# A four-layer graph network: the order of work inside the loops of layers 0 and 1

## What was changed

In layer 0's loop VectorE makes the messages and the counts before the node pass's `p1_second` rather than after it; ScalarE does both node-pass steps after the edge steps; TensorE runs sums, product, Gram, node product. In layer 1's loop VectorE updates the edge rows first, and takes the degrees of the next group a turn ahead; ScalarE starts the turn with the edge rows' squares and sums (`s1_norm`), then `p1_first`; TensorE runs Gram, sums, node product, product. No arithmetic is added or left out.

```diff
@@ -799,15 +799,21 @@
             each_group(pe, loop_b)
             def agg_and_p1(n, w):
 
+                def next_rows(q, i, u):
+                    p1_mm(q + ((n + 1) * EG + 2), i + ((n + 1) * (EG // 2) + 1), u)
+
                 def body(q, i, u, more):
+                    if n == 1:
+                        p1_gram(q + (n + 1) * EG)
                     agg_sums(n, q)
-                    if more:
-                        p1_mm(q + ((n + 1) * EG + 2), i + ((n + 1) * (EG // 2) + 1), u)
+                    if n == 1 and more:
+                        next_rows(q, i, u)
                     agg_product(n, q, w)
-                    if more:
-                        p1_gram(q + ((n + 1) * EG + 1))
+                    if n == 0:
+                        p1_gram(q + (n + 1) * EG)
+                        if more:
+                            next_rows(q, i, u)
                 p1_mm((n + 1) * EG + 1, (n + 1) * (EG // 2), 1)
-                p1_gram((n + 1) * EG)
                 each_group(pe, body)
 
 
@@ -1093,16 +1099,15 @@
             A(NS[:, :], RR, ACT.Sqrt).then_inc(ns_sq.sem, 1)
             ns_ready.passed(act)
             def loop_c(q, i, u, more):
-                if more:
-                    p1_second(q + (EG + 1), i + (EG // 2 + u), 1 - u)
                 agg_sums(0, q)
                 if more:
 
                     wait(act, ag["cnt"], ag["cnt"].done(q))
                     agg_eq(0, q + 1)
-                if more:
+                agg_rows(0, q, i, u)
+                if more:
+                    p1_second(q + (EG + 1), i + (EG // 2 + u), 1 - u)
                     p1_first(q + (EG + 2), u)
-                agg_rows(0, q, i, u)
 
 
             agg_eq(0, 0)
@@ -1130,23 +1135,20 @@
                 A(SD3, SS3, ACT.Sqrt, bias=eps_ln[:, 0:1], scale=1.0 / D).then_inc(s1["sqrt"].sem, 1)
 
             def loop_d(q, i, u, more):
-                if more:
-                    p1_second(q + (2 * EG + 1), i + (EG + u), 1 - u)
+                s1_norm(q)
+                p1_first(q + (2 * EG + 1), 1 - u)
+                if more:
                     s1_degree(q + 1)
                 agg_sums(1, q)
                 if more:
-                    p1_first(q + (2 * EG + 2), u)
+                    agg_eq(1, q + 1)
+                    p1_second(q + (2 * EG + 1), i + (EG + u), 1 - u)
                 agg_rows(1, q, i, u)
-                if more:
-                    agg_eq(1, q + 1)
-                    s1_norm(q + 1)
 
 
             p1_second(2 * EG, EG, 0)
             s1_degree(0)
-            p1_first(2 * EG + 1, 1)
             agg_eq(1, 0)
-            s1_norm(0)
             each_group(act, loop_d)
             def s2_first(q):
                 wait(act, s2["r"], s2["r"].prev(q))
@@ -1600,7 +1602,6 @@
             with dve.Fori(0, EG // 2) as i:
                 for u in (0, 1):
                     q = i * 2 + u
-                    p1_this(1, q, i, u)
                     wait(dve, ag["mmT"], ag["mmT"].prev(q))
                     for k in range(G):
                         last = ts(scratch(M)[:, k, :], row(Z, q, k), col(NS, q, k), None, ALU.mult)
@@ -1608,35 +1609,45 @@
                     wait(dve, ag_st[u], i * 16)
                     wait(dve, ag["eqf"], ag["eqf"].done(q))
                     dve.tensor_reduce(PT[:, u, :, D], scratch(EQF), axis=AX.X, op=ALU.add).then_inc(ag["cnt"].sem, 1)
+                    p1_this(1, q, i, u)
                     p1_next(1, q, u)
             boundary(0, CW)
-            with dve.Fori(0, EG // 2) as i:
-                for u in (0, 1):
-                    q = i * 2 + u
-                    wait(dve, gathered[u], i * (16 * G) + (2 * 8 * G * EG + 16 * G))
-                    ts(CS, GS[:, u, :, D], 1.0, None, ALU.max).then_inc(s1["c"].sem, 1)
-                    wait(dve, s1["c"], s1["c"].done(q))
-                    hold(dve)
-                    dve.reciprocal(RC[:, span(q)], CS).then_inc(s1["rc"].sem, 1)
-                    p1_this(2, q, i, u)
-                    wait(dve, s1["nd"], s1["nd"].done(q))
-                    for k in range(G):
-                        last = stt(out=row(YS, q, k), in0=GS[:, u, k, 0:D], scalar=col(ND, q, k), in1=row(YS, q, k),
-                                   op0=ALU.mult, op1=ALU.add)
-                    last.then_inc(s1["y"].sem, 1)
-                    p1_next(2, q, u)
-                    wait(dve, ag["m"], ag["m"].prev(q + EG))
-                    invert(s1["r"], q, R3, SD3, s1["sqrt"])
-                    wait(dve, s1["r"], s1["r"].done(q))
-                    tt(RW, R3, NS[:, span(q)], ALU.mult).then_inc(s1["rw"].sem, 1)
-                    wait(dve, s1["rw"], s1["rw"].done(q))
-                    for k in range(G):
-                        last = ts(scratch(M)[:, k, :], row(YS, q, k), RW[:, k:k + 1], None, ALU.mult)
-                    last.then_inc(ag["m"].sem, 1)
-                    wait(dve, ag["m"], ag["m"].done(q + EG))
-                    for k in range(G):
-                        last = ts(row(YS, q, k), row(YS, q, k), R3[:, k:k + 1], None, ALU.mult)
-                    last.then_inc(s1["x1"].sem, 1)
+            def s1_degree(q, i, u):
+                wait(dve, gathered[u], i * (16 * G) + (2 * 8 * G * EG + 16 * G))
+                ts(CS, GS[:, u, :, D], 1.0, None, ALU.max).then_inc(s1["c"].sem, 1)
+                wait(dve, s1["c"], s1["c"].done(q))
+                hold(dve)
+                dve.reciprocal(RC[:, span(q)], CS).then_inc(s1["rc"].sem, 1)
+
+            def loop_d(q, i, u, more):
+                wait(dve, s1["nd"], s1["nd"].done(q))
+                hold(dve)
+                for k in range(G):
+                    last = stt(out=row(YS, q, k), in0=GS[:, u, k, 0:D], scalar=col(ND, q, k), in1=row(YS, q, k),
+                               op0=ALU.mult, op1=ALU.add)
+                last.then_inc(s1["y"].sem, 1)
+                if more:
+                    s1_degree(q + 1, i + u, 1 - u)
+                p1_this(2, q, i, u)
+                wait(dve, ag["m"], ag["m"].prev(q + EG))
+                invert(s1["r"], q, R3, SD3, s1["sqrt"])
+                wait(dve, s1["r"], s1["r"].done(q))
+                hold(dve)
+                tt(RW, R3, NS[:, span(q)], ALU.mult).then_inc(s1["rw"].sem, 1)
+                wait(dve, s1["rw"], s1["rw"].done(q))
+                hold(dve)
+                for k in range(G):
+                    last = ts(scratch(M)[:, k, :], row(YS, q, k), RW[:, k:k + 1], None, ALU.mult)
+                last.then_inc(ag["m"].sem, 1)
+                p1_next(2, q, u)
+                wait(dve, ag["m"], ag["m"].done(q + EG))
+                hold(dve)
+                for k in range(G):
+                    last = ts(row(YS, q, k), row(YS, q, k), R3[:, k:k + 1], None, ALU.mult)
+                last.then_inc(s1["x1"].sem, 1)
+
+            s1_degree(0, 0, 0)
+            each_group(dve, loop_d)
             boundary(1, D)
 
             def moments(st_bn, rows_, n):
```

## The program it belongs to

```python
# layer 0: GraphConv, norm 'both', then a linear layer over [aggregate, x]
norm_src = rsqrt(max(segment_sum(ones, src), 1)); norm_dst = rsqrt(max(segment_sum(ones, dst), 1))
h   = (x * norm_src[:, None]) @ W_conv
agg = segment_sum(h[src], dst) * norm_dst[:, None] + b_conv
x   = _layernorm(x + concatenate([agg, x], 1) @ W_aggr + b_aggr)
# layer 1: GraphConv, norm 'both', relu
h   = x * norm_src[:, None]
agg = segment_sum(h[src], dst) * norm_dst[:, None]
x   = _layernorm(x + relu(agg @ weight + bias))
# layers 2 and 3 follow (batch normalisations over all nodes; weighted aggregation)
```

## Where the time went without the edit

| | before |
|---|---|
| time, median of 3 runs | 2056.48 us (2054.91 to 2057.22) |
| profiled execution: its time, its span | 2053.78 us, 2052.1 us |
| busy: PE, DVE, ACT, POOL | 66%, 60%, 52%, 40% |
| layer 0's 14 turns, one `tensor_reduce` (L1610) in each | first starts at 335.9, last at 473.9 us |
| layer 1's 14 turns: scaling to messages (L1634) | first starts at 513.1, last at 717.6 us |

### Profiler output for the unedited kernel

One profiled execution on the slowest core, in us unless ns is written; L12 is line 12 of the kernel. 1 busy time (PEld: TensorE's weight loads), 2 busy tenths in 40 slices (PEclk: granted clock), 3 DMA queues, 4 the chain that ended last, 5 costly groups with the idle time before them and its releaser, 6 DMA issues.

```text
span 2052.1 us, 33675 instructions
## 1 busy us (share of the span) xinstructions
PE 1349.8 (66%) x7732; PEld 1084.8 (53%) x7732; DVE 1237.7 (60%) x4754; ACT 1072.8 (52%) x4475; POOL 828.0 (40%) x856
## 2 busy tenths in 40 slices
PE   3775657674666636766555554766789999998430
PEld 2443546663566534554454443544677778787420
DVE  5664777773676638885666662222547677776760
ACT  1332445663666624554454541223777677777980
POOL 4774771003544234554433304554012333332676
PEclk9896677996678768887676766889899999999565
DMA  3112443444776536562434337998127745545221
GB/s 81 46 46 85 146 135 105 130 136 103 106 120 110 124 72 140 121 133 81 131 101 134 107 100 142 171 170 165 63 89 262 262 149 156 153 151 152 84 87 39
DMA packets 224280, 250.60 MB, mean 122 GB/s; under 512 B 21353, under 2 KB 178166, under 8 KB 224234
## 3 DMA queue, kind: packets, MB, share of 16 engines
q1 hardware_dynamic: 202154, 212.28, 33.0%
q0 software_dynamic: 22080, 37.82, 15.7%
HBM read 145.88 MB, written 105.40 MB: 122 GB/s over the span
## 4 chain that ended last, share of the span: by engine, by line
PE 25%; DVE 10%; issue 8%; ACT 7%; DMA 7%; POOL 6%; DVEq 0%; ACTq 0%; POOLq 0%; SPq 0%
DMA GS<-sums,IX 5%; POOL out L665 3%; PE pX L946 3%; PE pZ L946 3%; POOL GS L572 3%; PE acc L938 2%; PE pY L938 2%; PE pY L867 2%; DVE WK L1660 2%; ACT WK L1286 1%; ACT WK L1018 1%; PE pZ L823 1%; PE pX L947 1%; PE pZ L947 1%; DMA WK<-sums 1%
## 5 line engine op out<-in xcount | busy, mean ns | idle before, releaser
L572 POOL DMA_INDIRECT GS<-sums,IX x294 | 286.9, 976 | 117.4 <-issue 85.8
L572 POOL DMA_INDIRECT GS<-in_x,IX x196 | 193.2, 986 | 75.9 <-issue 52.5
L742 PE MATMUL acc<-XM 128*128 128x129 f32 x784 | 130.1, 332 | 133.7 <-DVE XM L1562 133.7
L640 POOL TENSOR_TENSOR GS<-WK,pn 128x896 f32<-128x896 f32 x56 | 113.6, 2029 | 235.3 <-ACT pn L1333 235.3
L742 PEld LDWEIGHTS acc<-XM 128*128 128x128 f32 x784 | 118.7, 238 | 148.6 <-DVE XM L1562 148.6
L1018 ACT ACTIVATE WK<-WK 128x128 f32<-128x128 f32 x490 | 144.0, 295 | 48.1 <-DVE WK L1544 43.6
L1018 ACT ACTIVATE WK<-pX 128x128 f32<-128x128 f32 x350 | 91.0, 291 | 88.9 <-PE pX L736 54.4
L736 PEld LDWEIGHTS pX<-wM,WK 128*128 128x128 f32 x700 | 113.2, 253 | 25.8 <-issue 25.8
L736 PE MATMUL pX<-wM,WK 128*128 128x128 f32 x700 | 124.9, 349 | 0.0
L665 POOL DMA_INDIRECT out<-YS,OUTI x98 | 103.6, 1057 | 50.6 <-issue 28.3
L602 POOL DMA_INDIRECT sums<-LR,REPI x4 | 4.0, 1007 | 287.3 <-issue 172.0
(11 more groups left out here) (362 smaller groups left out, 4100.8 us busy)
## 6 DMA issues: line engine op xcount, KB each, us to landing
WK<-x_dram SPq DMA_DIRECT2D x60, 448.0 KB, 4.0
WK<-in_xT SPq DMA_DIRECT2D x58, 448.0 KB
x_dram<-WK SPq DMA_DIRECT2D x56, 448.0 KB, 5.3
out<-GS SPq DMA_DIRECT2D x56, 448.0 KB, 3.2
sums<-PT SPq DMA_DIRECT2D x42, 448.0 KB, 3.4
WK<-sums SPq DMA_DIRECT2D x28, 448.0 KB, 6.7
sums<-PT SPq DMA_DIRECT2D x14, 462.0 KB, 4.2
XM<-sums SPq DMA_DIRECT2D x14, 462.0 KB, 5.0
```

The lines of the kernel that those rows point to most:

```text
L572: pool.indirect_dma_start(GS[:, u, k, 0:width], None, rows_of, bass.IndirectOffsetOnAxis(ap=IX[:, u, k:k + 1], axis=0)).then_inc(gathered[ ...
L640: pool.tensor_tensor(GS[:, u, :, 0:D], scratch(10 + u), pn[:, u, 4, :].unsqueeze(2).broadcast_to([P, G, D]), ALU.mult)\
L742: last = mm(acc[:, 0, 0:D + 1], XM[:, k, 0:D], XM[:, k, 0:D + 1], start=False, stop=False, skip_group_check=True)
```

## Expected

Each loop was taken as bound by a ring of steps across engines, not by one engine. Savings of 13 us in layer 0 and 21 in layer 1, less 3 for start-up, gave 31 us less: 2026 us, between 2009 and 2048.

## Measured

The edit saved 1.3% of the run time.

The changed kernel took 2030.49 us (2028.85 to 2036.78, 4 runs) against 2056.85 us (2054.91 to 2058.41, 4 runs) of the kernel before: a ratio of 0.9867, 95% interval 0.9844 to 0.989. The profiled execution of the change has a span of 2027.4 us, that of before 2052.1 us.

A forecast was written before the change was run, and what follows sets the result against it.

The forecast's parts named there:

- the wait for the edge rows' squares: Layer 1's loop: VectorE waited about 2 us a turn for squares that stood last in ScalarE's turn and now come first.
- 13 for layer 0: Layer 0's loop: a turn falls from 10.65 to about 9.7 us, 13 us less over 14 turns.
- 21 for layer 1's turns: Layer 1's loop: 1.5 us less a turn, 21 us in all, from 15.7 us a turn on average.
- the start of layer 1: Start of layer 1's loop: gives back some 3 us, as one node step is no longer made ahead.
- VectorE's wait for the squares: Layer 0's loop: VectorE stands still 2.8 to 2.9 us a turn; 2.56 us of messages and counts go there.
- a ring: Layer 0's loop: node product 2.31, squares 2.35, copy 0.90, product 1.80, Gram 1.83, handovers 0.5: about 9.7 us a turn.
- the threat named as the strongest way to a slower kernel: Layer 0's loop: clock falls to half, turn about 15.6 us, total about 2110 us; chance of slower by over 0.2%: 0.09.
- the full-clock figure of 12.5 us a turn: Layer 1's loop: the turn left at full clock, from squares through messages, sums, copies and node squares to the rows' copy.
- four products at the low clock: Layer 1's loop: TensorE's four products, some 15 to 16 us, hold a turn at the low clock either way.
- the forecast's 14.3 us: Layer 1's loop before the change: the time of a turn where the clock was high, against 15.7 us on average.
- the forecast's ring: Layer 1's loop: squares 2.5, reciprocal and product 0.7, messages 1.5, sums 1.8, copies 1.8, node squares 2.6, rows' copy 1.4.

## Afterwards

### Why the prediction was right, and which terms were off

**The main cause of the gain is the new order in layer 1's loop, where VectorE no longer waits for ScalarE's squares.** Before, it lost 55.6 us there in 13 turns; after, it lost 33.0 us (22.2 to a new wait for the gather, 10.8 to the node rows' second squares), and the 13 turns became 21.7 us shorter, 15.6 to 14.0 us each. With layer 1's change alone the kernel was 0.9927 times the kernel before (about 15 us), with layer 0's alone 0.9965 times (about 7 us), with both 0.9867 times (26.4 us). The gains are local: layers 2 and 3 take the same time before and after. Within layer 1 no run moves the squares alone, so that they are the part of the new order that pays is read from the waits. The forecast named only the wait for the edge rows' squares, 27.4 us; the other 28.2 us were a wait for the node rows' first squares, which it did not mention and which went with it.

**The total, forecast 2026 us in 2009 to 2048, measured 2030.5: right in direction and size.** The forecast added up 13 us for layer 0, 21 for layer 1's turns, and took off 3 for the start of layer 1: 31 us. In the traces the two layers gave 22.5 us (5.9 and 16.6), and 2.3 us more came from code ahead of them that the change does not touch, which is chance. Layer 0 was counted 4 to 7 us too high and the start of layer 1 2 us too cheap, both in the same direction; layer 1's turns came within 1 us.

**Layer 0: forecast 13 us less, measured 6 to 9 us less.** The mechanism was right: moving 2.56 us of messages and counts into VectorE's wait for the squares leaves a ring, that is a closed chain of steps that each release the next, through node product, ScalarE's squares, copy, product and Gram. VectorE's wait did shrink, from 37.3 to 30.6 us over the loop. The mis-sized term is the turn, forecast at 9.7 us and measured at 10.2 (10.0 in four other runs with the same loop, 10.6 before). It was priced at full clock, where a turn in fact takes 9.3 to 9.4 us; but the granted clock fell from 0.98 to 0.88, because in the new order TensorE stands still for 1.9 to 2.3 us a turn ahead of the weight product, where the longest standstill had been 1.3 us. With seven products whose results nothing uses put into that standstill the clock was 0.98 again, a turn took 9.3 us, and the stretch fell by a further 12 to 15 us. So the threat named as the strongest way to a slower kernel, TensorE in the ring and a falling clock, was real; only it came for about a quarter of the time (a mean of 0.88 between 1 and 0.5), not for all of it. The Trainium skill, "TensorE: Matmul & The Clock Gate", section "A second HAM failure mode: psum-queue depth-cycling", describes a clock that swings between its two levels when the engine idles briefly and often between groups of products. This trace agrees in kind: the weight product took 1.80 us in one turn and 2.70 us in the next, with standstills of about 2 us ahead of both. That it was the standstill and not the denser work is shown by the filling, which adds work and brings the clock back.

**Layer 1: forecast 1.5 us a turn less, 21 us; measured 1.7 us a turn, 21.7 us.** The new order was worth what was counted for it. The discount from the full-clock figure of 12.5 us a turn was right in size and its reason only in part: not four products at the low clock (15 to 16 us) held a turn, but in the turns read the Gram products took 3.38 us, behind a standstill of 4 us, and the sums behind them 2.7, while the other products ran at full clock; the granted clock was 0.76 before and after. Nor was the forecast's 14.3 us wholly a turn at the high clock: the sums took 3.15 us in it. What the forecast did not see is a second ring. The new order takes the next group's degrees (edge counts that arrive with the gathered rows) right behind the update of the edge rows, so VectorE waits for the next gather with most of its turn still ahead. The update that frees a gather's buffer ends, the gather lands 16.4 us later (copy of the indices at 575.64 us, degrees at 592.05), and 11.5 us of VectorE's work follow to the next update: 27.9 us over two turns, 13.95 a turn, against a measured 14.0. Steps that follow one another round a turn add up to that turn in any case, so this sum only shows where the ring runs; the runs show whether it holds the turn. The ring through ScalarE and TensorE, with those two products slow, has 13.7 to 13.8 us, the turn that is left once the gather is out of it, so the two lie on top of each other. With the degrees taken behind the messages alone the turn was 13.8 us, with ten filling products ahead of the Gram products alone 13.7 us, with both 12.5 us, the figure that the forecast's ring gave for full clock.

**Starting up layer 1: forecast 3 us given back, measured 5.0.** The first messages come 31.0 us behind the boundary sum instead of 26.1. The reason given was that one node step is no longer made ahead, and the runs speak against it: VectorE waits 6.5 us for the second gather at the degrees, and with the degrees later that start took 23.7 us, 2.3 less than before the change. So this term had the right sign, 2 us too little, and a wrong reason.

**The ends of layer 0's loop** were not in the sum, and they cancel, which the forecast gave no reason for. The first messages come 6.5 us sooner behind the root, since they no longer stand behind a node step, and the boundary sum 6.4 us later behind the last counts, for the same reason turned round.

**Left open.** Why layer 0's stretch was 154.0 us in the changed kernel's profile and 150.6 to 151.0 in four others with the same code there is not known; the clock over the stretch was 0.87 against 0.88 to 0.89, which no run ties to it. The untouched code ahead of layer 0 varies by 6 us between profiles, and the kernel before by 10 us between chips. So times are compared here only by their ratio to the kernel before on the same chip, and a difference of a few us in one stretch is taken for noise.

### What to carry to other kernels

When work is moved into an engine's wait, write down the ring that will hold the turn next and price each TensorE step in it at both clock levels: a new standstill of 2 us a turn lowered the clock and cost layer 0 some 0.7 to 0.9 us a turn, more than the 0.4 to 0.6 us a turn that its loop kept (10.6 to 10.0 or 10.2 us). Where a step that needs a transfer can stand anywhere in a turn, try it late: here the early wait cost 7.3 us at the start of layer 1, and stood in one of the two rings that held its turn. And when taking away one wait brings little, look for a second ring of the same length before calling it harmless: here a wait moved to a later place and a clock brought back were worth 4 to 9 us each alone and 26 to 28 us together.

### What the runs showed of the hardware that was not expected

Adding work to the engine in the ring made both loops faster. Seven extra products a turn, 1.73 us, raised the granted clock in layer 0's turns from 0.88 to 0.98 and shortened the turn from 10.0 or 10.2 us to 9.3; in layer 1, with the degrees taken late in both kernels, ten extra products raised it from 0.74 to 0.99, and the kernel went from 0.9852 (0.9814 to 0.9891) to 0.9756 (0.9716 to 0.9795) times the kernel before. The gain in layer 0 shows in its stretch, but not clearly in the total. In both cases the added products fitted into time in which TensorE stood still.

The clock also fell with the engine busier on average. In layer 0's turns TensorE was busy for 100.6 of 139.5 us before, at 0.98, and for 107.2 of 133.6 us after, at 0.88, though part of the latter is the low clock itself. How the idle time is cut, 1.3 us at most or 2 us at a stretch, went with the clock here, and the busy share over the loop did not: 0.72 at clock 0.98 before, 0.80 at 0.88 after, 0.95 at 0.98 with the filling.
